# Key tiles of full height in the first attention of a four-stage kernel: a head's keys among zeros, copied strip by strip

## The chip, the cores and the metric

One NeuronCore of one Trainium2 chip runs the whole program. The metric is device time in microseconds, the median of several runs of one launch. The engines are TensorE (PE: matmuls, with weight loads as PEld), VectorE (DVE), ScalarE (ACT), GpSimd (POOL) and SyncE (SP, which issues most DMAs here). They run on their own instruction queues, each in order, and meet at semaphores.

## The reference

Tokens x are 2 x 512 rows of 512 features in float32. Four stages follow one another, each `x = layernorm(x + stage(x))`:

1. attention with 8 heads of 8 features over 512 keys of each batch,
2. a gated feed-forward (512 to 1792 to 512, silu),
3. an attention within each token, over 32 heads of 16 features,
4. a second gated feed-forward (512 to 1376 to 512).

The change is in the first:

```python
qk = (x @ Wqk_w.T + Wqk_b).reshape(b, n, H, E, 2)
q = jnp.transpose(qk[..., 0], (0, 2, 1, 3))
k = jnp.transpose(qk[..., 1], (0, 2, 1, 3))
v = (x @ Wv_w.T + Wv_b).reshape(b, n, H, E)
v = jnp.transpose(v, (0, 2, 1, 3))
scores = jnp.einsum('bhqd,bhkd->bhqk', q, k)
attn = jax.nn.softmax(scores, axis=-1) / jnp.asarray(HEAD_DIM ** 0.5, x.dtype)
out = jnp.einsum('bhsl,bhlv->bhsv', attn, v)
out = jnp.transpose(out, (0, 2, 1, 3)).reshape(b, n, H * E)
return out @ Wo_w.T + Wo_b
```

## The kernel before, in words

**Stacks.** To keep accuracy with the fast float32r matmuls, a head's 8 query or key features are written as 32 numbers: high part, low part, high part again, and room for a row maximum and constants. Four heads make 128 columns. `Kst` and `Qst` hold such stacks with tokens in partitions; `transpose_stack(n)` (L517) turns one of eight stacks (n = 4 x batch + 2 x half of the heads, + 1 for queries) on PE into a PSUM bank, and `evacuate_stack(n)` copies it to `KT[b]` or `QT[b]` in SBUF: heads in 32-partition strips, tokens along the free axis. Stack 1 is copied by DVE (L1101), all others by ACT (L902), each in one 128x512 copy.

**Groups and steps.** The four groups are (batch, half of the heads). In a group, `scores_for_max` (L550) makes 16 products of 128 queries x 512 keys, one head each; DVE takes the row maximum of each (L1111). `split_max` splits the maxima in two parts and writes them into `Qst`, PE transposes that stack again (`transpose_max`, L517), and ACT copies it over QT (`evacuate_max`, L907), so that the next product yields scores less their maximum. `scores_transposed(u, i)` (L573) makes four products of 128 keys x 256 queries for head i, u being a half of the queries in a group (u = 0 to 7); ACT takes the exponential (L915) into `PT`, and `weigh_values(u, kt)` (L593) multiplies with the values, four heads in four 32-column parts of the array. Both score products read the 32 partitions of one head alone: `rows = slice(32 * r, 32 * r + 32)`.

**The order.** It is written out by hand. PE's loop goes over the groups; in group g it has first two products for the maxima of group g + 1, the transposes of the maxima and two parts of the last unit's values, then eight steps. A step is `scores_transposed(u, i)`, with two more products for the maxima of the next group after its second and fourth matmul, then up to one part of `weigh_values` of the unit before. Between the steps stand the transposes of batch 1's stacks (n = 4 to 7, at the steps that `STACK_STEP` names), later those of the first batch's output (L610, L618), the output projection (L632) and the transposes of the normalised tokens (L643). All transposes of group work go through bank 7. PE waits before `scores_transposed` for the exponential two steps back, before an L550 for the maximum two products back, before `weigh_values(u, 0)` for the four exponentials of unit u, and before a transpose into bank 7 for the copy of what stood there. ACT goes step by step: the exponential, then what copies belong to that step (L902, output L922, oT L926, xh L931). POOL meanwhile splits weight units of the next stage into high and low parts (L476 to L480), in three portions that each wait for a group's maxima; their loads are on SP's queue.

**At the start** POOL clears small tiles and constants (L391 to L403), PE multiplies a tile of zeros twelve times (L767) and projects queries, keys and values (L509, L511). DVE copies these for batch 0 (L1086), ACT for batch 1 (L896). The 16 products of group 0 come before the loop.

**After the first attention** come the gate and up products (L491, L493, L495), whose first waits for all exponentials and for the layernorm of the first four token tiles.

Of the kernel before, what the change touches and what calls it, by code (L numbers as in the profile page):

```python
# [28 lines left out]
P = 128  # L29
B, N, D = 2, 512, 512  # L30
# [11 lines left out]
STACKS_ON_VECTOR = (1,)  # L42
STACK_STEP = {(0, 1): 4, (0, 3): 5, (1, 1): 6, (1, 3): 7}
GROUPS = 4
# [32 lines left out]
def build(nc, xT, x, wqkv, bqkv, wo, eye, eye16, units, unit_scale, b1, ffn1_scale, out):  # L77
    with ExitStack() as ctx:
# [40 lines left out]
        s0 = ExitStack()  # L119
        QT, KT, Qst, Kst, V0 = [], [], [], [], []  # L120
        for b in range(B):
            QT.append(sb(f"QT{b}", [P, 2, N], F32R, s0))
            KT.append(sb(f"KT{b}", [P, 2, N], F32R, s0))
            Qst.append(sb(f"Qst{b}", [P, TB, H0, STACK], F32R, s0))
            Kst.append(sb(f"Kst{b}", [P, TB, H0, STACK], F32R, s0))
            V0.append(sb(f"V0{b}", [P, TB, H0, 32], F32, s0))
# [75 lines left out]
        pe_S1, pe_C1 = sem("pe_S1"), sem("pe_C1")  # L202
        act_T = sem("act_T")
        act_W = sem("act_W")
        act_exp = sem("act_exp")
# [47 lines left out]
        def stack_read(n):  # L253

            if n in STACKS_ON_VECTOR:
                return dve_T, STACKS_ON_VECTOR.index(n) + 1
            return act_T, n + 1 - sum(v < n for v in STACKS_ON_VECTOR)

# [229 lines left out]
        def _(pe):  # L488
# [32 lines left out]
            def transpose_stack(n):  # L521

                b, i = divmod(n, 4)
                if n == 0:
                    pe.wait_ge(got["eye"], 16)
                if n < 2:
                    pe.wait_ge(dve_stack, n + 1)
                elif n < 4:
                    pe.wait_ge(act_qkv1, n - 1)
                else:  # L530
                    pe.wait_ge(pool_stack, i % 2 + 1)
                if n == 4:
                    pe.wait_ge(act_W, 1)
                if n > 4:
                    pe.wait_ge(*stack_read(n - 1))
                transpose_heads(stack_bank(n), (Kst, Qst)[i % 2][b], i // 2).then_inc(pe_T, 1)


            def scores_for_max(group, products):
                b, g = divmod(group, 2)  # L540
                for m in products:
                    n = 16 * group + m
                    t, r = divmod(m, 4)
                    if m == 0:
                        pe.wait_ge(*stack_read(2 * group))
                        pe.wait_ge(*stack_read(2 * group + 1))
                    if n >= 2:
                        pe.wait_ge(dve_max, n - 1)
                    rows = slice(32 * r, 32 * r + 32)
                    nc.tensor.matmul(bank[n % 2], QT[b][rows, g, t * P:(t + 1) * P], KT[b][rows, g, :],  # L550
                                     start=True, stop=True).then_inc(pe_S, 1)


            def transpose_max(group):
                b, g = divmod(group, 2)
                pe.wait_ge(dve_mparts, group + 1)
                pe.wait_ge(*((act_qkv1, 4), stack_read(7), (act_W, 2), (act_oT, 1))[group])
                transpose_heads(7, Qst[b], g).then_inc(pe_W, 1)


            def scores_transposed(u, i, products=()):
# [7 lines left out]
                if n >= 2:  # L569
                    pe.wait_ge(act_exp, n - 1)  # L570
                rows = slice(32 * i, 32 * i + 32)
                for kt in range(TB):
                    mm = nc.tensor.matmul(  # L573
                        banks[1 + n % 2][:, kt // 2, (kt % 2) * 256:(kt % 2) * 256 + 256],
                        KT[b][rows, g, kt * P:(kt + 1) * P],
                        QT[b][rows, g, half * 256:(half + 1) * 256], start=True, stop=True)
                    if kt == TB - 1:
                        mm.then_inc(pe_ST, 1)
                    if kt % 2 == 1 and products:
                        scores_for_max(u // 2 + 1, products[kt // 2:kt // 2 + 1])  # L580
# [307 lines left out]
        def _(act):  # L888
# [10 lines left out]
            def evacuate_stack(n):  # L899
                act.wait_ge(pe_T, n + 1)  # L900
                b, i = divmod(n, 4)
                nc.scalar.copy((KT, QT)[i % 2][b][:, i // 2, :], bank[stack_bank(n)]).then_inc(act_T, 1)  # L902

# [60 lines left out]
            for group in range(GROUPS):  # L964
                evacuate_max(group)
                for i in range(8):
                    u = 2 * group + i // 4
                    exponential(u, i % 4)
                    if i == 7 or (i == 2 and group):
                        evacuate_output(u - 1)  # L970
                    n = STACK_STEP.get((u, i % 4), 1)
                    if n not in STACKS_ON_VECTOR:
                        evacuate_stack(n)
                    if (u, i % 4) == (5, 3):
# [99 lines left out]
        def _(dve):  # L1074
# [23 lines left out]
            def evacuate_stack(n):  # L1098
                dve.wait_ge(pe_T, n + 1)
                b, i = divmod(n, 4)  # L1100
                nc.vector.tensor_copy((KT, QT)[i % 2][b][:, i // 2, :], bank[stack_bank(n)]).then_inc(dve_T, 1)  # L1101

# [117 lines left out]


            for t in range(TB):
                evacuate_qkv(t)
# [3 lines left out]
            for group in range(GROUPS - 1):  # L1227
                split_max(group)
                maxima(group + 1, range(2))
                for i in range(8):  # L1230
                    u = 2 * group + i // 4
                    maxima(group + 1, next_maxima(i))
                    if STACK_STEP.get((u, i % 4)) in STACKS_ON_VECTOR:
                        evacuate_stack(STACK_STEP[u, i % 4])
                    if (u, i % 4) == (5, 1):
# [219 lines left out]
```

## Time and profile before

| what | us |
|---|---|
| median of 3 runs | 602.23 |
| lowest and highest | 602.15, 604.55 |
| the profiled execution, its own time | 606.28 |
| its span, first to last instruction | 604.3 |
| PE busy in the span | 578.3 |
| POOL busy | 328.0 |
| DVE busy | 307.0 |
| ACT busy | 194.2 |

The span is shorter than the execution's own time by what lies around the instructions, 2.0 us. Busy times are from the profile's records; matmuls are pipelined, so the busy time of PE holds the overlap of one matmul's end with the next one's start. In rows, a form such as 32*128 is rows x columns of the array that a matmul uses, and 128x512 is partitions x elements of an operand. Some of the program's float32 matmuls appear as two records. PEclk is the granted TensorE clock as a share of 2.4 GHz; 0.50 is 1.2 GHz.

### The profile page before, as it was taken

How to read it: one execution, taken by the hardware profiler on the slowest of the kernel's cores; microseconds unless marked ns; L12 is line 12 of the kernel's file. 1: busy time of each engine (PE TensorE's matmuls, PEld its weight loads, DVE VectorE, ACT ScalarE, POOL GpSimd, SP SyncE). 2: the span in 40 equal slices, each digit the busy share in tenths (PEclk: the TensorE clock that was granted, in tenths of full speed). 3: DMA queues.
4: the chain of work that ended last, by engine and by line, in shares of the span. 5: the costliest groups of instructions: out<-in, count | busy, mean ns of one | idle time of the engine just before them, and what ended most of it. 6: DMA issues, size and time to landing. Idle time of an engine off the chain costs nothing.

```text
span 604.3 us, 9023 instructions
## 1 busy us (share of the span) xinstructions
PE 578.3 (96%) x3574; PEld 445.8 (74%) x3574; DVE 307.0 (51%) x455; ACT 194.2 (32%) x330; POOL 328.0 (54%) x324
## 2 busy tenths in 40 slices
PE   9989999999999999999999997999996989999996
PEld 6555455478888888888888886888885768888884
DVE  1563661647346454322002659699988345544166
ACT  1134543523222222222000011688877343333000
POOL 2164320101789757667659779256565429877611
PEclk9855765899999999999999999799999879999999
DMA  8210110000354543211112213223222003322112
GB/s 292 75 39 32 36 35 1 1 1 1 109 205 140 152 162 108 82 37 53 53 53 87 74 37 119 70 63 95 56 55 55 1 1 103 91 85 70 53 52 87
DMA packets 24700, 44.14 MB, mean 73 GB/s; under 512 B 2513, under 2 KB 5842, under 8 KB 24658
## 3 DMA queue, kind: packets, MB, share of 16 engines
q1 hardware_dynamic: 20144, 34.50, 19.6%
q10 hardware_dynamic: 4514, 9.05, 4.4%
q8 instruction: 30, 0.49, 0.3%
q14 instruction: 12, 0.10, 0.1%
HBM read 37.25 MB, written 2.10 MB: 65 GB/s over the span
## 4 chain that ended last, share of the span: by engine, by line
PE 70%; issue 13%; POOL 11%; DVE 3%; ACT 2%; POOLq 0%; DVEq 0%; ACTq 0%
PE banks L491 19%; PE banks L493 18%; PE banks L495 14%; PE banks L593 4%; PE banks L573 4%; PE banks L550 3%; PE banks L509 2%; POOL z L368 2%; POOL ring L480 2%; POOL vs L375 2%; PE banks L517 2%; DVE smax L1111 2%; POOL cT L366 1%; POOL rstd L350 1%; PE banks L632 1%
## 5 line engine op out<-in xcount | busy, mean ns | idle before, releaser
L491 PE MATMUL banks<-xh,ring 128*128 128x512 f32 x400 | 160.4, 401 | 3.7 <-issue 3.3
L493 PE MATMUL banks<-xl,ring 128*128 128x512 f32 x400 | 158.5, 396 | 1.1 <-issue 1.1
L480 POOL TENSOR_TENSOR ring<-raw,ring 128x512 fp32r<-128x512 f32 x75 | 100.9, 1345 | 5.9
L491 PEld LDWEIGHTS banks<-xh,ring 128*128 128x128 f32 x400 | 76.9, 192 | 22.0 <-issue 5.3
L493 PEld LDWEIGHTS banks<-xl,ring 128*128 128x128 f32 x400 | 76.9, 192 | 16.4 <-issue 0.5
L476 POOL TENSOR_TENSOR ring<-raw,uscale 128x512 fp32r<-128x512 f32 x42 | 44.6, 1061 | 81.6 <-PE banks L495 53.5
L495 PE MATMUL banks<-xh,ring 128*128 128x512 f32 x224 | 87.2, 389 | 0.0
L491 PE MATMUL banks<-ring,hid 128*128 128x512 f32 x184 | 71.8, 390 | 0.0
L495 PE MATMUL banks<-ring,hid 128*128 128x512 f32 x184 | 71.6, 389 | 0.0
L350 POOL TENSOR_TENSOR rstd<-mv,half 128x1 f32<-128x1 f32 x32 | 19.3, 604 | 94.3 <-DVE mv L1178 93.4
L948 ACT CAST hid<-hf 128x512 fp32r<-128x512 f32 x46 | 28.6, 621 | 113.4 <-DVE hf L1202 74.8
L1111 DVE TENSOR_REDUCE smax<-banks 128x1 f32<-128x512 f32 x64 | 41.7, 688 | 31.9 <-PE banks L550 31.6
L1214 DVE TENSOR_TENSOR hid<-hf,hid 128x512 fp32r<-128x512 f32 x46 | 40.9, 890 | 33.1 <-ACT hid L948 33.1
L1020 ACT COPY vbd<-vT 32x128 f32<-32x128 f32 x120 | 51.1, 426 | 11.8 <-DVE vT L1317 7.1
L1202 DVE TENSOR_TENSOR hf<-banks,sg 128x512 f32<-128x512 f32 x28 | 19.3, 691 | 60.1 <-PE banks L495 46.2
L495 PEld LDWEIGHTS banks<-xh,ring 128*128 128x128 f32 x224 | 42.1, 188 | 8.7
L478 POOL TENSOR_TENSOR raw<-raw,uscale 128x512 f32<-128x512 f32 x42 | 48.2, 1147 | 0.0
L1162 DVE TENSOR_TENSOR z<-banks,x_tok 128x512 f32<-128x512 f32 x16 | 11.0, 690 | 70.9 <-PE banks L495 52.0
L476 POOL TENSOR_TENSOR ring<-raw,ones 128x512 fp32r<-128x512 f32 x33 | 35.7, 1081 | 19.3 <-PE banks L493 15.4
L915 ACT ACTIVATE PT<-banks 128x1024 f32<-128x1024 f32 x32 | 32.7, 1027 | 37.2 <-PE banks L573 37.2
L931 ACT CAST xh<-banks 128x512 fp32r<-128x512 f32 x24 | 13.3, 585 | 89.6 <-PE banks L643 89.6
L491 PE MATMUL banks<-w_qkv,xh 128*128 128x512 f32 x96 | 39.4, 410 | 0.5 <-DVE kpad L1296 0.5
(127 smaller groups left out, 933.3 us busy)
## 6 DMA issues: line engine op xcount, KB each, us to landing
raw<-units SPq DMA_DIRECT2D x87, 256.0 KB, 2.6
scan<-units ACTq DMA_DIRECT2D x8, 1024.0 KB, 5.8
kbd<-kT SPq DMA_DIRECT2D x32, 128.0 KB, 2.4
x_tok<-x SPq DMA_DIRECT2D x1, 2048.0 KB, 9.5
out<-x_tok SPq DMA_DIRECT2D x8, 256.0 KB, 2.0
xT<-xT SPq DMA_DIRECT2D x4, 256.0 KB, 5.6
xT<-xT SPq DMA_DIRECT2D x2, 512.0 KB, 6.6
bias<-b SPq DMA_DIRECT2D x1, 768.0 KB, 4.4
```

Of the source, the lines that this page charges most:

```text
L350: nc.gpsimd.tensor_tensor(rstd[:, n % 2:n % 2 + 1], mv[:, n % 2, 1:2], half[:], ALU.pow)\
L476: ins = nc.gpsimd.tensor_tensor(hi, w, by, ALU.mult)
L478: ins = nc.gpsimd.tensor_tensor(w, w, by, ALU.mult)
L480: nc.gpsimd.tensor_tensor(lo, w, hi.bitcast(F32), ALU.subtract).then_inc(w_ready, 1)
L491: nc.tensor.matmul(psum, sh, mh, start=first, stop=False)
L493: mm = nc.tensor.matmul(psum, sh, ml, start=False, stop=last and sl is None)
L495: mm = nc.tensor.matmul(psum, sl, mh, start=False, stop=last)
L915: nc.scalar.activation(PT[u % 2][:, i].rearrange("p k n -> p (k n)"), banks[1 + n % 2][:].rearrange("p k n -> p (k n)"), ACT.Exp).then_inc ...
L948: nc.scalar.copy(hid(layer, j)[:, 0, b * N:(b + 1) * N], hf[:, kk % 2, :]).then_inc(act_hh, 1)
L1020: ins = nc.scalar.copy(to[:, :, g, j, 0:E1], vT[32 * g:32 * g + 32].rearrange("p e (s i) -> p s e i", i=4)[:, :, :, j])
L1111: nc.vector.tensor_reduce(smax[:, t, h:h + 1], bank[n % 2], AX.X, ALU.max, negate=True).then_inc(dve_max, 1)
L1214: tt(h[:, 1, b * N:(b + 1) * N], hf[:, kk % 2, :], h[:, 0, b * N:(b + 1) * N].bitcast(F32), ALU.subtract).then_inc(dve_hl, 1)
```

## The change

The four tiles of keys in strips (`KT`, 128x2x512 for each batch) go. Three tiles `KM` of 128x4x512 come in their place: for each head of a group a full-height slab, in which only the head's own 32 partitions hold keys and the other 96 are zero. DVE clears the three tiles at the program's start. Groups 0, 1 and 2 use tiles 0, 1 and 2, and group 3 uses tile 0 again, in which the strips stand at the same places. Both score products now take all 128 partitions of `QT` and of a slab. Strips are copied by ACT one at a time (32x512, four for a stack of keys, semaphore `act_K`): those of stacks 0 and 2 four in a row, those of stacks 4 and 6 one after each exponential of units 0 and 2. Stacks 5 and 7, queries, are copied after the first exponential of units 1 and 3. The transposes of stacks 4 to 7 move to other steps, as `STACK_STEP` says.

```diff
-STACK_STEP = {(0, 1): 4, (0, 3): 5, (1, 1): 6, (1, 3): 7}
+STACK_STEP = {(0, 0): 4, (1, 0): 5, (2, 0): 6, (3, 0): 7}
...
-        QT, KT, Qst, Kst, V0 = [], [], [], [], []
+        QT, Qst, Kst, V0 = [], [], [], []
+        KM = [sb(f"KM{i}", [P, 4, N], F32R, s0) for i in range(3)]
         for b in range(B):
             QT.append(sb(f"QT{b}", [P, 2, N], F32R, s0))
-            KT.append(sb(f"KT{b}", [P, 2, N], F32R, s0))
...
         def stack_read(n):
 
+            if n % 2 == 0:
+                return act_K, 2 * n + 4
             if n in STACKS_ON_VECTOR:
                 return dve_T, STACKS_ON_VECTOR.index(n) + 1
-            return act_T, n + 1 - sum(v < n for v in STACKS_ON_VECTOR)
+            return act_T, n // 2 + 1 - sum(v < n for v in STACKS_ON_VECTOR)
...
-                if n == 4:
-                    pe.wait_ge(act_W, 1)
-                if n > 4:
+                if n in (4, 6):
+                    pe.wait_ge(act_W, n // 2 - 1)
+                if n in (5, 7):
                     pe.wait_ge(*stack_read(n - 1))
...
                     if m == 0:
-                        pe.wait_ge(*stack_read(2 * group))
                         pe.wait_ge(*stack_read(2 * group + 1))
+                    if m < 4:
+                        pe.wait_ge(act_K, 4 * group + m + 1)
                     if n >= 2:
                         pe.wait_ge(dve_max, n - 1)
-                    rows = slice(32 * r, 32 * r + 32)
-                    nc.tensor.matmul(bank[n % 2], QT[b][rows, g, t * P:(t + 1) * P], KT[b][rows, g, :],
+                    nc.tensor.matmul(bank[n % 2], QT[b][:, g, t * P:(t + 1) * P], KM[group % 3][:, r, :],
                                      start=True, stop=True).then_inc(pe_S, 1)
...
-                pe.wait_ge(*((act_qkv1, 4), stack_read(7), (act_W, 2), (act_oT, 1))[group])
+                pe.wait_ge(*((act_qkv1, 4), stack_read(5), stack_read(7), (act_oT, 1))[group])
...
-                rows = slice(32 * i, 32 * i + 32)
                 for kt in range(TB):
                     mm = nc.tensor.matmul(
                         banks[1 + n % 2][:, kt // 2, (kt % 2) * 256:(kt % 2) * 256 + 256],
-                        KT[b][rows, g, kt * P:(kt + 1) * P],
-                        QT[b][rows, g, half * 256:(half + 1) * 256], start=True, stop=True)
+                        KM[u // 2 % 3][:, i, kt * P:(kt + 1) * P],
+                        QT[b][:, g, half * 256:(half + 1) * 256], start=True, stop=True)
...
-                nc.scalar.copy((KT, QT)[i % 2][b][:, i // 2, :], bank[stack_bank(n)]).then_inc(act_T, 1)
+                if i % 2:
+                    nc.scalar.copy(QT[b][:, i // 2, :], bank[stack_bank(n)]).then_inc(act_T, 1)
+                    return
+                for r in range(4):
+                    key_strip(n, r)
+
+            def key_strip(n, r):
+                act.wait_ge(pe_T, n + 1)
+                if r == 0 and n < 6:
+                    act.wait_ge(dve_zero, n // 2 + 1)
+                if r == 0 and n == 6:
+                    act.wait_ge(pe_ST, 8)
+                rows = slice(32 * r, 32 * r + 32)
+                nc.scalar.copy(KM[n // 2 % 3][rows, r, :], bank[stack_bank(n)][rows, :]).then_inc(act_K, 1)
...
-                    n = STACK_STEP.get((u, i % 4), 1)
-                    if n not in STACKS_ON_VECTOR:
-                        evacuate_stack(n)
+                    if u in (0, 2):
+                        key_strip(4 + u, i % 4)
+                    elif i == 4 and group < 2:
+                        evacuate_stack(5 + 2 * group)
...
+            for group in range(3):
+                nc.vector.memset(KM[group][:].bitcast(F32), 0.0).then_inc(dve_zero, 1)
             for t in range(TB):
                 evacuate_qkv(t)
```

**PE, units 0 and 1 of group 0.** Before, from the first step on (banks1 and banks2 take the scores for the exponential, banks0 those for the maxima, banks3 the transposes and the weighed values):

```order
L573 MATMUL banks1<-QT0,KT0 128x256 [waits act_W,act_T]
L573 MATMUL banks1<-QT0,KT0 128x256
L550 MATMUL banks0<-KT0,QT0 128x512 [waits dve_max]
L573 MATMUL banks1<-QT0,KT0 128x256 x2
L550 MATMUL banks0<-KT0,QT0 128x512 [waits dve_max]
L573 MATMUL banks2<-QT0,KT0 128x256 x2
L550 MATMUL banks0<-KT0,QT0 128x512 [waits dve_max]
L573 MATMUL banks2<-QT0,KT0 128x256 x2
L550 MATMUL banks0<-KT0,QT0 128x512 [waits dve_max]
L517 MATMUL banks3<-ident,Kst1 128x128 [waits act_W,pool_stack]
L517 MATMUL banks3<-ident,Kst1 128x128 x3
```

The same place of the change (L575, L553 and L520 are what L573, L550 and L517 were):

```order
L575 MATMUL banks1<-QT0,KM0 128x256 [waits act_W,act_T,act_K]
L575 MATMUL banks1<-QT0,KM0 128x256
L553 MATMUL banks0<-KM1,QT0 128x512 [waits dve_max,act_K]
L575 MATMUL banks1<-QT0,KM0 128x256 x2
L553 MATMUL banks0<-KM1,QT0 128x512 [waits dve_max,act_K]
L520 MATMUL banks3<-ident,Kst1 128x128 [waits act_W,pool_stack]
L520 MATMUL banks3<-ident,Kst1 128x128 x3
L575 MATMUL banks2<-QT0,KM0 128x256 x2
L553 MATMUL banks0<-KM1,QT0 128x512 [waits dve_max]
L575 MATMUL banks2<-QT0,KM0 128x256 x2
L553 MATMUL banks0<-KM1,QT0 128x512 [waits dve_max]
```

The transposes of stack 4 came after the second step and now come after the first, and the products wait for strips (`act_K`) in place of a whole stack.

**ACT, group 0.** Before (KT1 and QT1 are batch 1's stacks):

```order
L907 CAST QT0<-banks3 128x512 [waits pe_W]
L915 ACTIVATE PT0<-banks1 128x1024 [waits pe_ST]
L915 ACTIVATE PT0<-banks2 128x1024 [waits pe_ST]
L902 CAST KT1<-banks3 128x512 [waits pe_T]
L915 ACTIVATE PT0<-banks1 128x1024 [waits pe_ST]
L915 ACTIVATE PT0<-banks2 128x1024 [waits pe_ST]
L902 CAST QT1<-banks3 128x512 [waits pe_T]
L915 ACTIVATE PT1<-banks1 128x1024 [waits pe_ST]
L915 ACTIVATE PT1<-banks2 128x1024 [waits pe_ST]
L902 CAST KT1<-banks3 128x512 [waits pe_T]
```

And now (KM2 is the third tile of slabs; L930 is the exponential):

```order
L922 CAST QT0<-banks3 128x512 [waits pe_W]
L930 ACTIVATE PT0<-banks1 128x1024 [waits pe_ST]
L917 CAST KM2<-banks3 32x512 [waits dve_zero,pe_T]
L930 ACTIVATE PT0<-banks2 128x1024 [waits pe_ST]
L917 CAST KM2<-banks3 32x512 [waits pe_T]
L930 ACTIVATE PT0<-banks1 128x1024 [waits pe_ST]
L917 CAST KM2<-banks3 32x512 [waits pe_T]
L930 ACTIVATE PT0<-banks2 128x1024 [waits pe_ST]
L917 CAST KM2<-banks3 32x512 [waits pe_T]
L930 ACTIVATE PT1<-banks1 128x1024 [waits pe_ST]
L905 CAST QT1<-banks3 128x512 [waits pe_T]
```

One copy of 128 partitions after every second exponential has become a strip after each of four, then a copy of queries after the fifth.

## Rows read from the trace of the kernel before

**Rows 1.** The page: TensorE's granted clock in 40 equal slices, in tenths.

```profile
PEclk9855765899999999999999999799999879999999
```

**Rows 2.** Windows: stretch; its us; PE, PEld, DVE, ACT, POOL busy; PEclk; DMA share, GB/s.

```profile
20.00:34.10 14.10, 12.65 (x39) 6.42 (x38) 10.99 (x19) 1.81 (x4) 3.14 (x6) 0.70 0.00 1
35.90:55.90 20.00, 19.14 (x94) 11.68 (x94) 9.49 (x16) 10.31 (x12) 10.49 (x11) 0.50 0.15 40
55.90:74.60 18.70, 17.79 (x119) 9.15 (x118) 10.76 (x18) 9.44 (x11) 8.90 (x9) 0.68 0.15 43
74.60:98.90 24.30, 22.74 (x133) 12.32 (x129) 11.79 (x22) 10.36 (x14) 4.86 (x5) 0.57 0.08 22
98.90:111.00 12.10, 12.10 (x57) 5.68 (x57) 2.66 (x6) 2.63 (x3) 0.55 (x1) 0.50 0.01 1
111.00:124.60 13.60, 12.37 (x111) 7.07 (x109) 8.75 (x20) 8.79 (x13) 2.15 (x3) 1.00 0.01 2
```

**Rows 3.** Windows: a stretch within group 0, all engines.

```profile
46.40:53.80 7.40, 7.40 (x40) 4.43 (x36) 3.09 (x7) 2.83 (x4) 0.62 (x1) 0.50 0.01 2
```

**Rows 4.** Timeline of PE: three places (start us, us, line, operands, array form, shapes).

```profile
1.09 4.71 PE L767 MATMUL banks<-zeros 128*128 128x512 bf16 x12 [1.09 <-POOL zeros L391]
...
57.76 1.94 PE L593 MATMUL banks<-PT,V 128*32 128x256 f32 x16
...
106.09 3.78 PE L632 MATMUL banks<-w_o,oT 128*128 128x512 f32 x4
```

**Rows 5.** Chain that ended last, two steps of group 1 (start us, us, what).

```profile
69.89 0.72 PE banks L573 x2
70.62 0.43 PE banks L550 x2
71.04 0.43 PE banks L573 x2
71.47 1.01 PE banks L593 x8
72.48 1.15 PE banks L573 x4
73.63 1.01 PE banks L593 x8
```

**Rows 6.** The same chain in group 3.

```profile
115.02 0.44 PE banks L643 x4
115.45 0.67 PE banks L573 x4
116.12 0.57 PE banks L593 x8
...
117.93 0.59 PE banks L643 x4
```

**Rows 7.** The same chain in the first gate product.

```profile
126.22 0.23 PE banks L491
```

**Rows 8.** Groups of ACT by line and form (busy us, mean ns, idle before).

```profile
L1020 ACT COPY vbd<-vT 32x128 f32<-32x128 f32 x120 | 51.1, 426 | 11.8 <-DVE vT L1317 7.1 <-PE banks L758 3.3
L915 ACT ACTIVATE PT<-banks 128x1024 f32<-128x1024 f32 x32 | 32.7, 1027 | 37.2 <-PE banks L573 37.2
L922 ACT COPY OT<-banks 128x256 f32<-128x256 f32 x8 | 3.0, 370 | 1.2 <-PE banks L593 1.2
...
L902 ACT CAST KT<-banks 128x512 fp32r<-128x512 f32 x4 | 2.3, 585 | 5.9 <-PE banks L517 5.9
```

**Rows 9.** Timeline of DVE and POOL: a memset, the first evacuations, maxima.

```profile
1.78 0.70 POOL L401 MEMSET V<- 128x736 f32 x1
...
7.66 0.36 DVE L1086 COPY qkv<-banks 128x192 f32<-128x192 f32 x1 [7.66 <-PE banks L511]
...
9.67 0.36 DVE L1086 COPY qkv<-banks 128x192 f32<-128x192 f32 x1 [1.66 <-PE banks L511]
...
63.29 3.85 DVE L1111 TENSOR_REDUCE smax<-banks 128x1 f32<-128x512 f32 x6 [0.54 <-PE banks L550]
```

More of the change, by code:

```diff
@@ L203, in build @@
         act_T = sem("act_T")
+        act_K, dve_zero = sem("act_K"), sem("dve_zero")
         act_W = sem("act_W")
@@ L1100, in evacuate_stack @@
                 b, i = divmod(n, 4)
-                nc.vector.tensor_copy((KT, QT)[i % 2][b][:, i // 2, :], bank[stack_bank(n)]).then_inc(dve_T, 1)
+                nc.vector.tensor_copy(QT[b][:, i // 2, :], bank[stack_bank(n)]).then_inc(dve_T, 1)
             def maxima(group, products):
@@ L1232, in _ @@
                     maxima(group + 1, next_maxima(i))
-                    if STACK_STEP.get((u, i % 4)) in STACKS_ON_VECTOR:
-                        evacuate_stack(STACK_STEP[u, i % 4])
                     if (u, i % 4) == (5, 1):
```

## The prediction

> **What bounds the kernel now.** I read the page first. In its line of TensorE's (PE's) granted clock [rows 1] slices 3 to 7 (30 to 106 us, the first attention) stand at 5 to 7 tenths, and all but one of the others at 8 or more. Then the busy times by stage [rows 2]: from 35.9 to 111.0 us PE is busy 71.8 of 75.1 us, while VectorE (DVE), ScalarE (ACT) and GpSimd (POOL) have 34.7, 32.7 and 24.8 us of work there, and PE's granted clock is 0.50, 0.68, 0.57 and 0.50. So this part is bound by PE, and mostly by a PE at the lower of its two levels, 1.2 GHz. Only the first stretch (20.0 to 34.1 us) is paced by DVE's maxima (11.0 of 14.1 us). After 124.6 us PE is next to never idle for long and runs at 2.4 GHz; whatever the first attention gives up or costs moves all the rest along, so it reaches the end one for one.
>
> What did PE do when the clock stayed low? From 46.4 to 53.8 us it was busy 7.40 of 7.40 us, and the clock was 0.50 [rows 3]. Much of its work there are score matmuls with 32 rows of the array (L573 and L550). What ran before the clock rose is in [rows 4]: twelve full-height matmuls of a **zero** tile at the program's start (the first slice of the clock is at 9 tenths or more), sixteen L593 one after the other, with 128 rows (the next L573 quartets run at the faster pace), the 128-row L632 (1.00 from 111.0 us, [rows 2]). So full height came before each rise, and zeros count as well as data. The change makes every score matmul 128 rows high, the added rows being zeros. That is the whole argument for a rise.
>
> **What a step costs now and will cost.** A step is four L573, two L550 and, in most steps, one L593 group (8 records). At 1.2 GHz [rows 5]: 0.72 + 0.43 + 0.43 + 1.01 = 2.59 us with the two L550; without them 1.15 + 1.01 = 2.16. Two L550 alone would need 2 x 512 columns at 1.2 GHz, 0.85 us, so 0.42 of it is hidden behind L573, by matmuls in different row groups that run together. At 2.4 GHz a step without L550 takes 0.67 + 0.57 = 1.24 us [rows 6], and a 128-row matmul of 512 columns 0.23 us [rows 7]. With full height nothing runs together any more, so I add the L550 whole: 1.24 + 2 x 0.23 = **1.70 us** against 2.59. For four transposes I take 0.55, between the 0.44 and 0.59 of [rows 6]; the L593 group is 0.57.
>
> Here a rule of the Trainium skill speaks against the change. The trace shows row-group overlap worth 0.42 us per step at 1.2 GHz. TensorEngine Tiling (Array Packing), "Key Properties", says tiles of the array work in parallel, and its table puts 4 row tiles at up to 4x. By its full figure the lost overlap would eat most of the gain; the trace, where the four L573 of a step share one row group and cannot overlap with each other, shows 0.42 us.
>
> **Group by group**, PE's work at 2.4 GHz, plus waits:
>
> - Group 1 (55.9 to 74.6 us, 18.7): 16 L550 3.7, eight L573 quartets 5.4, eight L593 groups 4.6, three transposes 1.7: 15.3. ACT now does, in the first four steps, an exponential (1.03) and a strip. A strip has 32 partitions x 512; the rows of [rows 8] give 0.585 for 128x512 and 0.426 for 32x128, so fewer partitions buy nothing, and I take 0.585 (ends 0.43 and 0.7). That is 1.6 us a step against PE's 1.70, but 1.13 in the two steps without L593, and the exponential after them also waits for L922 (0.37): PE, which needs the exponential two steps back and the fourth strip before transpose 7, waits about 0.9. 16.2 us: **-2.5** (a mean clock of 0.68 says that 6.7 us of this group are at 2.4 GHz already).
> - Group 0 (35.9 to 55.9, 20.0): seven L550 pairs 3.2, L573 5.4, four L593 2.3, two transposes 1.1: 12.0. No L593 stands in its first four steps, so ACT's 1.6 us sets them: +0.9. I expect it to begin at 1.2 GHz, some 3 us: +1.0. 13.9: **-6.1**.
> - Group 2 (74.6 to 98.9, 24.3): 3.7 + 5.4 + 4.6 + four transposes (one of maxima, three for the output) 2.2 = 15.9. PE waits for DVE's normalisation, which stands behind a maximum (about one maximum, 0.6), for an exponential delayed by L922 (0.4), and before the transposes of the maxima for the copy of oT (L926): exponential 1.03, L922 0.37 and a copy of 0.585 less the L593 and transposes beside them (0.57 + 0.55), with the hops 1.0. 17.9: **-6.4**.
> - Group 3 to 111.0 (12.1, all at 1.2 GHz): transposes 0.55, two L593 1.1, two steps of 1.24, four records of L632 at half their 3.78 [rows 4], 1.9, two L573 quartets 1.3: 7.4. **-4.7**. What follows is at 2.4 GHz already and has no L550: 0.
> - The first stretch: DVE's maximum is 0.64 us [rows 9], 16 of them 10.3, and it stays the pacer; PE's clock matters for the start-to-end time only. 0, ends -1.5 and +1.5. The strips of stack 0 are used at the rate they come (0.585 each against a maximum of 0.64); L896 for the second batch slides 3 x 0.585 = 1.7 us behind them, which is covered by project0(6) and (7) and the six products before the stacks are wanted. If that cover were gone: +1.7.
> - Three zeroings of 128x2048 on DVE: no such row exists. POOL's memset of 128x736 took 0.70 us (1.95 for 2048), DVE's reduction of 512 elements 0.64 (2.6 for 2048): 5.8 to 7.7 us in all. DVE has nothing to do until 7.66 us [rows 9] and its next piece has 1.66 us of slack. 0, at worst +1.
> - The transposes 4 to 7 move from steps 1, 3, 5 and 7 (all in group 0 and 1) to 0, 4, 8 and 12: in the sums above. What the diff takes from DVE's loop never ran, since stack 1 alone is on DVE. POOL's three weight units of a group are 10.5 us of work [rows 2] and fit into 14 us as into 20; the queues of the DMAs carry nothing new.
>
> Sum: -2.5 - 6.1 - 6.4 - 4.7 = **-19.7 us**. Against the profiled execution that is 606.3 to 586.6. Its time is 4 us over the median of the three runs, which is 602.2, and the stretches at issue are early ones that both have alike, so I subtract the same from the median: 582.5, and say **583**.
>
> **Rivals.**
>
> *The clock does not rise (chance 0.08; slower).* PE keeps 1.2 GHz in the score steps, height makes no difference, and the overlap is gone: 21 steps with L550 pairs in groups 0 to 2 cost 0.43 us more, 9 us, and the waits for strips 2: 613. It decides this way if the clock follows how busy the engine is and not what fills the array. TensorE: Matmul & The Clock Gate, Part 1, has it so: the throttle goes with how busy PE has recently been. By that, the stretch of [rows 3], 7.40 us of 7.40 busy, should have been at 2.4 GHz, and the trace shows 0.50; so the rule as put does not hold here, and the chance is small. Zeros being no work to the chip is excluded by the first row of [rows 4].
>
> *The clock rises and falls (0.12).* Waits on DVE and ACT inside a step let it fall again, as it does inside groups 1 and 2 now, whose means of 0.68 and 0.57 [rows 2] lie between the levels. With half of the 75 us at either level: half the gain, 592.
>
> *ACT becomes the pacer (0.07).* Strips and exponentials form one chain with PE and every hop adds 0.2 us: eight steps of 2.2 instead of 1.7, and two transposes that wait whole exponentials, +5: 588. Against it: only eight of 32 steps have a strip.
>
> *No change (0.04).* The clock rises where it does now and little else, and the lost overlap pays for it: 602.
>
> My own case has 0.69. A measurement of this kernel can tell about 0.5% (3 us) from no change. Faster: 0.69 + 0.12 + 0.07 = 0.88; same 0.04; slower 0.08. The range goes from 577 (all waits above hidden, and the first stretch 1.5 shorter) to 592 (the half case), which leaves out the two last cases and some of the edges.
>
> **What would show it.** Right: a granted clock of 1.00 in the line of the page in nearly all of 39 to 105 us; group starts some 14, 16 and 18 us apart; step with L550 and L593 at 1.7 us; the first gate matmul (L491) at about 105 us instead of 124.6, and every later stage shifted by the same 19 to 20 us. Wrong: a clock of 0.50 with PE busy beside 128-row score matmuls (then 2.59 becomes 3.0 us per step); L575 waiting for ACT's PT in most steps (ACT as pacer); or a first DVE evacuation much later than 7.7 us.

## The result, and the profile after

The changed kernel takes 581.58 us (median of 4 runs, 580.09 to 581.78) against 602.19 us (4 runs, 601.83 to 604.55): a ratio of 0.9644, 95% interval 0.9615 to 0.9674. That is 20.6 us less, where 19.7 were forecast (583 us). A few runs fall in a slower state, with a lower mean clock: the ratios in this document leave them out, the medians do not, and the profiles of e6_zero_twice and e10_zero_four below were taken of such a run (596.42 and 613.70 us, the longest of each).

Where the time went is seen in PE's granted clock, in the row of the page that answers to [rows 1]:

```profile
PEclk9969999999999999999999998999997999999998
```

Only slice 3 is left of the five slow slices. Windows of the changed kernel, cut where the old ones of [rows 2] were cut (first score product after the copy of QT, starts of the groups, last transposes of the maxima, first gate product); columns as in [rows 2]:

```profile
36.10:50.40 14.30, 13.92 (x87) 9.82 (x87) 9.55 (x16) 10.41 (x13) 8.28 (x9) 0.86 0.22 55
50.46:66.08 15.62, 15.39 (x126) 9.63 (x125) 10.68 (x18) 12.09 (x17) 9.88 (x10) 1.00 0.17 53
66.08:83.70 17.62, 15.88 (x129) 9.97 (x128) 11.49 (x22) 10.55 (x14) 6.17 (x6) 1.00 0.11 31
83.70:103.40 19.70, 18.50 (x164) 10.97 (x164) 11.16 (x25) 11.43 (x16) 2.71 (x4) 1.00 0.00 1
103.40:579.30 475.90, 457.71 (x2942) 376.80 (x2942) 250.03 (x348) 147.33 (x268) 293.12 (x270) 0.99 0.25 76
```

PE's busy time fell with each group. The other engines' work is near what it was [rows 2], but for ACT, whose strips take it from 9.44 to 12.09 us in group 1. The groups are still nearly all PE. Group 0 went from 20.0 to 14.3 us, group 1 from 18.7 to 15.6, group 2 from 24.3 to 17.6, and from there to the first gate product from 25.7 to 19.7. A step, in the chain that ended last (compare [rows 5]; L575, L553, L595, L520 are now what L573, L550, L593, L517 were):

```profile
68.18 0.43 PE banks L575 x2
68.62 0.23 PE banks L553
68.85 0.23 PE banks L575 x2
69.08 0.24 PE banks L553
69.32 0.57 PE banks L595 x8
69.89 0.43 PE banks L575 x2
```

From 68.18 to 69.89 it is 1.71 us, against 2.59 before. L553 now takes its whole 0.23 us in the chain: nothing overlaps. What the change adds on ACT shows in its timeline in group 0 (start, us, line): exponential and strip without a gap between them.

```profile
41.96 1.03 ACT L930 ACTIVATE PT<-banks 128x1024 f32<-128x1024 f32 x1
43.02 0.58 ACT L917 CAST KM<-banks 32x512 fp32r<-32x512 f32 x1
43.62 1.03 ACT L930 ACTIVATE PT<-banks 128x1024 f32<-128x1024 f32 x1
44.67 0.58 ACT L917 CAST KM<-banks 32x512 fp32r<-32x512 f32 x1
45.27 1.02 ACT L930 ACTIVATE PT<-banks 128x1024 f32<-128x1024 f32 x1
```

And the zeroing on DVE, with the first evacuation that had to come after it (timeline of the start):

```profile
1.22 1.76 DVE L1239 MEMSET KM<- 128x2048 f32 x1 [1.22 <-PEq L1464]
3.37 1.76 DVE L1239 MEMSET KM<- 128x2048 f32 x1 [0.38 <-issue]
...
5.50 1.76 DVE L1239 MEMSET KM<- 128x2048 f32 x1 [0.37 <-issue]
...
8.14 0.36 DVE L1102 COPY qkv<-banks 128x192 f32<-128x192 f32 x1 [0.87 <-PE banks L514]
```

DVE was still idle for 0.87 us before its first evacuation. That evacuation is 0.5 us later than in [rows 9] because PE's first projection is. The start differs that much between profiles without a cause in the kernel: the same evacuation comes at 7.19 us in e9_tuned and at 8.49 us in e11_after_again, which have the same start.

A trap in these two profiles: their spans differ by 25.0 us, the medians by 20.6. The first gate product came at 124.57 us and comes at 103.46, 21.1 earlier. The other 3.9 us are behind it (479.7 against 475.8 us), in stages whose code is the same. The clock falls to 1.2 GHz at up to four places there, for about 22.6 us in all in the profile of before and 13.7 in that of the change; in the profiles of all the runs below it is between 6.9 and 22.6 us, and the time behind the first gate product between 474.3 and 479.8. So the experiments below are read by two numbers: the medians, and the time of the first gate product in the profile, which those stretches don't touch. The second comes from one profile each: it holds the start's differences (up to 1.3 us), and for the old kernel it may be late: its runs go from 597 to 607 us, and its profile is of a long one (606.28 us).

### The profile page after: what moved, and what is told of

Read it like the earlier page. It is cut to its first block, busy times and chain, and to the rows that moved or that the text cites. A ratio compares the mean times of both kernels' runs of the same rounds, so it can differ in the third digit from the quotient of the medians.

```text
span 579.3 us, 9053 instructions
## 1 busy us (share of the span) xinstructions
PE 554.2 (96%) x3574; PEld 438.1 (76%) x3574; DVE 313.5 (54%) x458; ACT 200.6 (35%) x342; POOL 329.2 (57%) x324
## 4 chain that ended last, share of the span: by engine, by line
PE 68%; issue 13%; POOL 12%; ACT 4%; DVE 3%; POOLq 0%; DVEq 0%; ACTq 0%
PE banks L494 20%; PE banks L496 19%; PE banks L498 14%; PE banks L595 3%; PE banks L575 3%; PE banks L553 2%; POOL z L371 2%; PE banks L512 2%; POOL ring L483 2%; POOL vs L378 2%; DVE smax L1127 2%; POOL cT L369 2%; POOL rstd L353 2%; POOL ring L479 1%; ACT vbd L1036 1%
## 5 line engine op out<-in xcount | busy, mean ns | idle before, releaser
L496 PEld LDWEIGHTS banks<-xl,ring 128*128 128x128 f32 x400 | 76.1, 190 | 16.2 <-issue 0.5
L1230 DVE TENSOR_TENSOR hid<-hf,hid 128x512 fp32r<-128x512 f32 x46 | 42.4, 922 | 33.1 <-ACT hid L963 33.1
L498 PEld LDWEIGHTS banks<-ring,hid 128*128 128x128 f32 x184 | 34.5, 188 | 7.2
L494 PEld LDWEIGHTS banks<-ring,hid 128*128 128x128 f32 x184 | 34.5, 188 | 7.1
```

The lines of the kernel that those rows point to most:

```text
L494: nc.tensor.matmul(psum, sh, mh, start=first, stop=False)
L496: mm = nc.tensor.matmul(psum, sh, ml, start=False, stop=last and sl is None)
L498: mm = nc.tensor.matmul(psum, sl, mh, start=False, stop=last)
L1230: tt(h[:, 1, b * N:(b + 1) * N], hf[:, kk % 2, :], h[:, 0, b * N:(b + 1) * N].bitcast(F32), ALU.subtract).then_inc(dve_hl, 1)
```

## The experiments

Theory: the score matmuls' height of 128 rows puts PE's clock up, zeros as good as data, and this is worth more than the overlap that it gives up. Rivals: the order of transposes and the strips made the gain; or any further full-height work would have done it. "Before" is the old kernel, measured beside each.

| run | median us (range) | before, beside it | ratio (95%) | first gate product, us |
|---|---|---|---|---|
| the change | 581.58 (580.09 to 581.78) | 602.19 | 0.9644 (0.9615 to 0.9674) | 103.5 |
| e1_rows32 | 599.03 (594.86 to 602.45) | 603.59 | 0.993 (0.9891 to 0.9969) | 123.4 |
| e2_max_full | 623.09 (619.70 to 625.42) | 603.59 | 1.0334 (1.0257 to 1.0411) | 146.0 |
| e3_exp_full | 616.54 (614.71 to 623.63) | 603.59 | 1.0275 (1.0182 to 1.0367) | 135.9 |
| e4_rows64 | 596.85 (590.38 to 601.10) | 603.59 | 0.9885 (0.9847 to 0.9924) | 119.2 |
| e5_old_order | 582.87 (581.98 to 583.25) | 603.70 | 0.9667 (0.9614 to 0.9719) | 105.1 |
| e6_zero_twice | 591.49 (586.70 to 596.42) | 601.52 | 0.9798 (0.9730 to 0.9867) | 114.5 |
| e7_zero_matmuls | 602.79 (597.84 to 603.95) | 603.70 | 0.9988 (0.9956 to 1.0019) | 123.9 |
| e8_spread | 579.44 (578.51 to 582.97) | 603.70 | 0.9626 (0.9582 to 0.9670) | 102.8 |
| e9_tuned | 578.98 (576.56 to 581.04) | 603.70 | 0.9607 (0.9564 to 0.9650) | 100.1 |
| e10_zero_four | 609.57 (601.10 to 613.70) | 601.52 | 1.0082 (1.0034 to 1.0130) | 133.7 |
| e11_after_again | 581.28 (579.71 to 583.11) | 601.52 | 0.9655 (0.9607 to 0.9703) | 103.8 |
| e12_warm_start | 576.60 (575.71 to 578.35) | 603.20 | 0.9584 (0.9544 to 0.9624) | 99.1 |

### Height undone, all else kept

```diff
+                    rows = slice(32 * r, 32 * r + 32)
-                    nc.tensor.matmul(bank[n % 2], QT[b][:, g, t * P:(t + 1) * P], KM[group % 3][:, r, :],
+                    nc.tensor.matmul(bank[n % 2], QT[b][rows, g, t * P:(t + 1) * P], KM[group % 3][rows, r, :],
...
+                rows = slice(32 * i, 32 * i + 32)
-                        KM[u // 2 % 3][:, i, kt * P:(kt + 1) * P],
-                        QT[b][:, g, half * 256:(half + 1) * 256], start=True, stop=True)
+                        KM[u // 2 % 3][rows, i, kt * P:(kt + 1) * P],
+                        QT[b][rows, g, half * 256:(half + 1) * 256], start=True, stop=True)
```

> The changed kernel with one thing undone: both score products read the 32 partitions of their head again (tiles, strips, zeroing and order stay). If the height of the score matmuls raised the clock: granted clock back at 0.5 to 0.7 between 40 and 105 us, first gate product about 20 us later, 601 to 606 us. If the new order and the strips made the gain: 580 to 586 us, and the clock high all the same.

The clock went back. The window 40 to 98 us of e1_rows32:

```profile
40.00:98.00 58.00, 55.25 (x325) 30.07 (x322) 30.90 (x54) 32.08 (x40) 21.15 (x20) 0.62 0.11 34
```

PE is busy 55.25 of 58.00 us at a mean clock of 0.62. The first gate product is 19.9 us later than in the change, and only 1.2 us earlier than before it. By the medians the height is worth 17.4 us (599.03 against 581.58), and the order, the strips and the rest of the change 4.6 (603.59 against 599.03; by the ratio 0.7%, with an interval of 0.3 to 1.1%, which does not hold zero). So height makes most of the gain by either number, 17 to 20 us; what is left for the rest lies between 1 and 5 us. The 599 is a little under what I expected.

This run also speaks against another reading, that the clock stays low because PE keeps turning between matmuls of different height, and not because they are low. From 39.1 to 45.4 us it has nothing but 32-row products, so no such turn, and from 40 to 45 us PE is busy 4.95 of 5.00 us; the clock is 0.50. In the change the same steps brought the rise: from 36.10 to 40.20 us PE was busy 4.10 of 4.10 us with 128 rows, at 0.50, and at 1.00 from there. The windows, e1_rows32 first, then the change (columns as in [rows 2]):

```profile
40.00:45.00 5.00, 4.95 (x21) 3.49 (x18) 4.43 (x7) 4.54 (x6) 4.68 (x5) 0.50 0.23 69
```

```profile
36.10:40.20 4.10, 4.10 (x16) 3.73 (x17) 1.70 (x3) 1.60 (x2) 3.94 (x5) 0.50 0.25 64
```

### Height for one kind of product only

Of the edit above, e2_max_full has the second half (32 rows for the products of the exponential), e3_exp_full the first half (32 rows for those of the maxima).

> Only the products for the maxima have 128 rows; those for the exponential have 32. If height raises the clock in proportion to where it is: groups 0 to 2 mostly at 2.4 GHz, group 3, which has no product for maxima, as in the kernel before; 585 to 592 us. If both kinds are needed: 598 to 604.

> Only the products for the exponential have 128 rows; those for the maxima have 32 and may overlap again where the row groups allow. If height raises the clock: all groups mostly at 2.4 GHz, 581 to 588 us, and below the change only if overlap pays more at 2.4 GHz than I think (two L550 at 0.23 us). If both kinds are needed: 598 to 604.

Both missed, and by much: half of the change is slower than none of it. The chain of e2_max_full, in a stretch at 2.4 GHz (L576 has 32 rows, L553 128):

```profile
69.04 0.43 PE banks L576 x2
69.46 0.43 PE banks L553
69.89 0.43 PE banks L576 x2
70.32 0.42 PE banks L553
70.75 0.57 PE banks L596 x8
```

The step is 2.27 us in place of 1.71, at the same clock: a pair or an L553 in the middle takes 0.43 where it took 0.23. Each change between 32 and 128 rows costs 0.2 us, and there are three more of them in a step. The clock was low for most of the attention too. It came up only at 66 to 67 us, and fell again at 76 to 78. The clock rows of the two pages, e2_max_full first:

```profile
PEclk9955855589999999999999999899999799999998
```

```profile
PEclk9855858799999999999999999799999799999998
```

TensorEngine Tiling (Array Packing) in the Trainium skill, "Key Properties", says that a change of the tiling mode drains TensorE. The trace agrees, with 0.2 us a time.

So half of the score products at 128 rows did not bring the rise at 40 us, although PE was busy 24.00 of 24.00 us from 40 to 64 us in both. Whether both kinds of product are needed for it, or whether the turns between them keep the clock low here, is not shown.

### Half height

In e4_rows64 the slices of e1_rows32 are `64 * (r // 2)` to `64 * (r // 2) + 64` (and the same with i): a head and its zero neighbour.

> Both score products have 64 rows: a head and its neighbour, whose 32 rows are zero. If the clock follows the rows in use and 64 are enough: 578 to 586 us, since some overlap returns; if 64 rows are too few in part of the stretch: clock between, 586 to 598; if only full height counts: 600 to 606.

```profile
37.00:84.00 47.00, 46.72 (x246) 26.84 (x246) 23.03 (x38) 24.71 (x32) 24.02 (x22) 0.57 0.14 40
84.80:119.00 34.20, 31.51 (x256) 18.22 (x255) 19.97 (x42) 19.61 (x26) 2.71 (x4) 1.00 0.02 8
```

PE was busy 46.72 of 47.00 us at a mean clock of 0.57. The first gate product (119.2) lies between that of 32 rows (123.4) and of 128 (103.5), nearer to the former, and 596.85 us is in the middle case of the three. The clock stayed up from 84.8 us to the end of the attention.

### The old order, with bursts of strips

```diff
-STACK_STEP = {(0, 0): 4, (1, 0): 5, (2, 0): 6, (3, 0): 7}
+STACK_STEP = {(0, 1): 4, (0, 3): 5, (1, 1): 6, (1, 3): 7}
...
-                    if u in (0, 2):
-                        key_strip(4 + u, i % 4)
-                    elif i == 4 and group < 2:
-                        evacuate_stack(5 + 2 * group)
+                    if (u, i % 4) in STACK_STEP:
+                        evacuate_stack(STACK_STEP[u, i % 4])
```

with a fourth tile in `KM`, its zeroing and the waits that go with it.

> Full height as in the change, but a fourth tile for group 3, the transposes of stacks 4 to 7 back at their old steps, and each stack's four strips copied in one burst of 2.4 us on ACT. If height is nearly all of the gain: first gate product 0 to 3 us later than the change's 103.5, 581 to 586 us. If the one-by-one order matters: the exponentials behind each burst are late and group 0 takes 16 us or more in place of 14.4, first gate product at 107 or later.

The first gate product is 1.6 us later than the change's, and the median is 582.87 us, 1.3 more. The zeroing of a fourth tile is not seen in it, since the first score product for the exponential is at 36.19 us (36.10 in the change). From there to the transposes of group 1's maxima it is 17.4 us instead of 14.9, and PE waits 1.52 us of them for ACT's copy of stack 7; group 1 is then 1.0 shorter, 14.6 instead of 15.6. So the one-by-one copies and the new steps are worth about 1.6 us by one profile, not the gain itself. The intervals of the two ratios overlap.

### Zero matmuls beside 32-row products

e7_zero_matmuls is e1_rows32 with work added that computes nothing:

```diff
+                for _ in range(2):
+                    nc.tensor.matmul(banks[1 + n % 2][:, 0, :], zeros[:, 0:P], zeros[:], start=True, stop=True)
                 rows = slice(32 * i, 32 * i + 32)
```

> The kernel of e1_rows32 (score products of 32 rows) with two matmuls of the zero tile, 128 rows x 512 columns, put before each quartet for the exponential, into the bank that the quartet then overwrites. They compute nothing. If what raises the clock is full-height work as such, zeros or not: clock near 1.00 in 45 to 105 us, though 64 matmuls are added; a step is then near 1.7 to 1.9 us and the first gate product at 106 to 112 us, 584 to 591. If the clock stays as in e1_rows32: each pair costs 0.85 us at 1.2 GHz, first gate product near 145 us, over 615.

> As e7_zero_matmuls, with four zero matmuls of full height in each step in place of two. Two left the clock at 0.50 until 65 us and it was 1.00 from then to the end of the attention. If full-height work of any content raises the clock and two were only too few: 1.00 from about 40 us on, each step 0.85 us longer than a 32-row step at 2.4 GHz (about 1.65), so 2.5 us, and the first gate product at 120 to 128 us although 128 matmuls of nothing are in front of it; 598 to 606 us. If the late rise in e7 had another cause: 0.50 until 60 us or longer, steps of 4.3 us in it, first gate product after 135.

Neither case came as put. In e7_zero_matmuls the clock stayed at 0.50 until 65 us, and was 1.00 from there to the end of the attention, where e1_rows32, with the same score products, fell back twice:

```profile
36.00:65.20 29.20, 28.65 (x129) 14.59 (x130) 10.99 (x19) 12.03 (x15) 14.94 (x15) 0.50 0.14 39
65.30:80.30 15.00, 14.51 (x111) 7.37 (x112) 9.16 (x16) 11.09 (x14) 2.77 (x4) 1.00 0.09 30
80.30:99.80 19.50, 17.55 (x143) 9.12 (x143) 11.49 (x22) 10.11 (x14) 5.50 (x5) 1.00 0.10 28
```

Its 64 added matmuls cost about as much as the clock gave back (first gate product 123.9, against 123.4; by the medians they cost 3.8 us more, 602.79 against 599.03). The rise at 65 us stands behind the transposes and the sixteen value products of group 1, as those of the old kernel and of e1_rows32 (58 us) do. With four zeros a step (e10_zero_four) the profile has the rise at 57 us, and it held, but the price was higher: 133.7. This rise is still in group 0. In front of it are 3.8 us with nothing but 128-row work (52.9 to 56.7 us: eight value products, four transposes, four zeros); in e1_rows32 the same place has the value products and the transposes alone (45.4 to 47.4 us), and the clock stayed at 0.50. So zeros held the clock up once it was up, and in e10_zero_four they stood in front of its rise and very likely had a part in it.

That profile is of the longest run of e10_zero_four; the other nine lie between 601.10 and 610.05 us, and the four shortest have a mean clock of 0.978 to 0.982. An estimate from these means: 22 to 27 us at 1.2 GHz in the whole run, of which every profile has 7 or more behind the first gate product, so at most some 20 before it, where this profile has about 31. The low stretch must have been some 10 us or more shorter in those runs, which would bear zeros out. None of them was profiled, so where the clock rose in them is **not** shown.

The kernel also gives the price of height at 2.4 GHz. Timeline of PE in e10_zero_four, one step of 32-row products behind its zeros (L579, L554 and L599 are the two kinds of score product and the values):

```profile
77.17 0.38 PE L579 MATMUL banks<-QT,KM 32*128 32x256 f32 x1
77.17 0.50 PE L554 MATMUL banks<-KM,QT 32*128 32x512 f32 x1
77.39 0.51 PE L579 MATMUL banks<-QT,KM 32*128 32x256 f32 x3
77.74 0.39 PE L554 MATMUL banks<-KM,QT 32*128 32x512 f32 x1
78.06 0.64 PE L599 MATMUL banks<-PT,V 128*32 128x256 f32 x8
78.63 1.04 PE L576 MATMUL banks<-zeros 128*128 128x512 bf16 x4
```

From 77.17 to 78.63 are 1.46 us; with full height 1.71. The chain of e1_rows32, without zeros, has such a step at 2.4 GHz too, from 60.13 to 61.60 us. Height costs 0.25 us a step at equal clock, and the clock gives 1.13 (2.59 to 1.46).

### The zeroing doubled

```diff
+                step(nc.vector.memset(KM[group][:].bitcast(F32), 0.0))
                 nc.vector.memset(KM[group][:].bitcast(F32), 0.0).then_inc(dve_zero, 1)
```

> The change with every tile cleared twice, so DVE is busy with zeros until about 13.7 us instead of 7.3. If the single zeroing is hidden with 0.9 us to spare, the double one delays the first evacuation by 5.5 us, of which the first products hide none but two of them are already made: the first score product and the first gate product 3 to 5.5 us later, 584 to 587 us. If the zeroing shares something else with the start (POOL, DMA): more than 6 us.

It cost more than the forecast 3 to 5.5 us: in the profile the first score product for the exponential is at 47.07 us instead of 36.43 (e11_after_again), and the first gate product 10.7 us later. That profile is of the longest run. The other three, 586.70 to 592.73 us, are 5 to 11 us over e11_after_again's 581.28, in the middle 9.0. The windows say why:

```profile
9.20:14.40 5.20, 0.55 (x3) 0.28 (x3) 4.33 (x5) 0.00 (x0) 0.00 (x0) 0.78 1.01 376
14.40:29.20 14.80, 14.80 (x40) 11.65 (x40) 2.09 (x6) 0.62 (x1) 0.57 (x1) 0.50 0.23 85
```

PE waited 4.65 us for DVE's first evacuation, the clock fell behind that wait, and four projections ran at 1.2 GHz (2.9 us for eight L512 records where the change takes 1.6). The single zeroing is hidden, but only just. DVE is idle for 0 to 1.25 us between it and the first evacuation in the profiles of the kernels that clear three tiles once, and in e7_zero_matmuls and e9_tuned the evacuation starts as soon as the zeroing ends. Here 6.8 us more of it cost 10.7.

### Further: where strips go, group 2, and a warm start

e8_spread: strips after exponentials 0, 2, 4, 5 of the group, the transposes of stacks 5 and 7 two steps later.

```diff
-STACK_STEP = {(0, 0): 4, (1, 0): 5, (2, 0): 6, (3, 0): 7}
+STACK_STEP = {(0, 0): 4, (1, 2): 5, (2, 0): 6, (3, 2): 7}
...
-                    if u in (0, 2):
-                        key_strip(4 + u, i % 4)
-                    elif i == 4 and group < 2:
+                    if group < 2 and i in (0, 2, 4, 5):
+                        key_strip(4 + 2 * group, (0, 2, 4, 5).index(i))
+                    elif i == 6 and group < 2:
```

> The change with the strips of stacks 4 and 6 after the first, third, fifth and sixth exponential of the group instead of the first four, and the transposes of stacks 5 and 7 two steps later. If ACT's 1.6 us a step holds up the first four steps: groups 0 and 1 together 1 to 2 us shorter (30.0 now), 579 to 581. If not: same within 0.5 us.

From the first score product for the exponential to the transposes of group 2 it is 29.9 us (36.0 to 65.9), in the change 30.5 (36.1 to 66.6): 0.6, less than expected. Of that 0.5 is in group 0 and 0.1 in group 1.

e9_tuned has in addition DVE's `normalise_output` ahead of `maxima` in steps (5, 1) and (5, 2), and ACT's `evacuate_oT(0)` ahead of `evacuate_output(4)`.

> e8_spread, and in group 2 DVE normalises the output before the maxima of its step, and ACT copies oT before the output of the next unit. The wait of PE for DVE's o_norm (about 1.5 us) and part of the one for oT (0.4 of 1.9) should go: group 2 1.5 to 2 us shorter than 17.7, 577 to 580 us. If another wait takes their place: within 0.5 us of e8_spread.

Group 2, from the transposes of its maxima to those of group 3, is 16.2 us (64.3 to 80.5) instead of 17.2 (66.6 to 83.8, and the same in e8_spread): 1.0. The expectation set 17.7 against it and was high by half a microsecond, and 1.5 to 2 us were expected.

e12_warm_start is e9_tuned with ten matmuls of zeros at full height in PE's idle time behind DVE:

```diff
                 scores_for_max(0, range(m, m + 1))
+                if m == 6:
+                    pe.wait_ge(act_qkv1, 4)
+                if m >= 6:
+                    nc.tensor.matmul(bank[7], zeros[:, 0:P], zeros[:], start=True, stop=True)
```

> e9_tuned, and one matmul of the zero tile (128 rows x 512 columns, bank 7, which nobody holds then) after each of the last ten products of group 0, where PE otherwise idles behind DVE. If zeros at full height keep the clock up: no stretch at 1.2 GHz between 5 and 100 us (6.8 to 10 us of it now), and 1 to 2 us gained between the first score product and the first gate product, 576 to 579 us. If only real work counts: the same stretch stays, and the time with it, 578 to 581.

```profile
5.00:100.00 95.00, 91.62 (x638) 59.25 (x637) 60.84 (x114) 52.12 (x74) 32.67 (x34) 1.00 0.23 72
```

The clock is 1.00 from 5 to 100 us: the low stretch (31.2 to 38.0 us in e9_tuned) is gone, and zeros did it, without a change of height since their neighbours are 128 rows high too. From the first score product for the exponential to the first gate product: 64.0 us, in e9_tuned 65.7, in the change 67.4. It is the fastest kernel, 576.60 us; its range lies wholly under that of e11_after_again (579.71 to 583.11). e8_spread and e9_tuned are faster than the change by the profile. Their medians are lower too, but their ranges overlap with those of the change.

> The change itself once more, beside the others, to see what the same kernel gives in another profile and on another visit: 579 to 584 us, first gate product at 101 to 105 us, and the stretches at the low clock after it at other places.

The change again: 581.28 us and 103.8. The low clock before the gate products stood at nearly the same place in both profiles (29.9 to 40.2 us and 30.6 to 40.9), so it is no accident of one of them. Against what I expected, the low stretches behind the first gate product stood at the same places as well.

## Why the prediction was right, and where it was off

- **What bounds.** PE at 1.2 GHz with 32-row matmuls: right, and e1_rows32 shows it to be the height (19.9 us by the first gate product, 17.4 by the medians), with everything else of the change in place. In [rows 1] two slices outside the attention stand at 7, not one as I read; nothing hangs on it.
- **Zeros as the reason for the first rise.** The first row of [rows 4] and the first slice of [rows 1] don't show it as I read them: the windows have 1.00 from 0 us on, before any matmul ran. The durations do. In the trace before the change the zero matmuls take 0.63 us each at first and 0.38 us from about 5 us on, the paces of the two levels elsewhere, with only zeros before that. So the step was right, but its evidence was another than I named.
- **A step of 1.70 us**: measured 1.71. The overlap given up at 2.4 GHz was not in the sum by itself (I added the two L550 whole); measured, it is 0.25 us a step.
- **Groups**: forecast 13.9, 16.2, 17.9 and, for the part of group 3 at the low clock, 7.4 us. The first three measured 14.3, 15.6 and 17.6. The fourth, in the change from 83.8 us to PE's wait for the exponential at 90.3, took 6.6 us. What follows to the first gate product, put at no change, went from 13.6 to 13.1. So the total of 19.7 is near the 21.1 by the profiles through small misses of both signs: group 0 was 0.4 longer than forecast, the others 0.3 to 0.8 shorter.
- **ACT's strips** pace group 0 as forecast (1.65 us from one exponential to the next). Spreading them (e8_spread) gave 0.5 us there and 0.1 in group 1, where 0.9 had been put down for the wait in each: the wait in group 1 was mis-sized.
- **The first stretch**, 0: right in the sum (36.01 and 36.10 us), but made of a start 0.5 us later, of maxima held up by ACT's strips (the third starts at 23.98 us instead of 22.85), and of maxima that kept their 0.64 us pace until about 29.9 us, where the clock fell, instead of 25.6. So that it came out at nothing was luck.
- **Zeroing** was within its bounds of 5.8 to 7.7 us: 6.0 us with its gaps, and hidden. What I had put down for a lost cover, +1 at worst, was mis-sized: e6_zero_twice shows that a wait there takes the clock with it, 10.7 us in its profile for the 6.8 of more zeroing.
- **The rise at about 39 us** came at 40.2 and stayed. The low start of group 0 was put at 1.0 us; without it (e12_warm_start) the group is 1.65 us shorter, 12.64 us against 14.29 in e9_tuned.
- **What I did not see**: that changing the height costs 0.2 us each time. It did not enter the sum, since the change raises both products together and so adds no such turn. It would have, had only one been raised: the two halves cost 3.3% (e2_max_full) and 2.75% (e3_exp_full) where I expected some 2 to 4% of gain.
- **The rivals.** "The clock does not rise" and its price (2.59 to 3.0 us a step) were not met: the clock rose at 40.2 us. e1_rows32 shows that a busy PE alone does not bring that (55.25 of 58.00 us, 0.62). That zeros count as work is shown where they hold the clock (e12_warm_start) and at the program's start, where nothing else ran before the rise. Among 32-row products two a step did not raise it early (e7_zero_matmuls), and four stood in front of an earlier rise and very likely had a part in it (e10_zero_four).

What stays open: how early the clock rises in the shorter runs of e10_zero_four, why half of the products at full height did not raise it (e2_max_full, e3_exp_full), and what exactly the chip counts. That would need another series with the same kernel and other amounts of zeros.

## What to carry to other kernels

Read the granted clock of a stretch beside PE's busy time: busy and slow together meant here that the matmuls filled too few rows of the array, and zero-padding their contraction to 128 rows was worth more than the overlap of row groups (here 1.13 us of clock against 0.25 us of overlap in a step). Raise all neighbours together, since each change of height costs time (0.2 us here). Where PE must idle behind another engine, matmuls of zeros at the height of their neighbours can hold the clock for the work behind (e12_warm_start, 1.65 us in group 0).

## What the hardware showed that was not expected

- Turning between matmuls of 32 and 128 rows: 0.2 us each at 2.4 GHz (pieces of 0.43 us instead of 0.23).
- A wait of PE of 4.65 us at the start cost 10.7 us in that profile, since some 15 us of work behind it ran at 0.50; by the other runs 5 to 11.
- Ahead of the loop, where PE waits for DVE's maxima, the clock fell between 25.6 and 27.7 us in the profiles with products for the maxima of 32 rows, and between 29.9 and 32.0 us in those with 64 or 128 rows and no added zeros, e2_max_full with 128 rows for these products alone among them. e6_zero_twice, whose start is another, is left out of this.
- The twelve zero matmuls at the start take 4.1 to 5.3 us in all, by when the clock rises among them: after some seven of them in e9_tuned, after all twelve in e1_rows32.
- 64 full-height matmuls of zeros, added to e1_rows32, moved the first gate product by 0.5 us and the median by 3.8: most of their cost came back in clock.
- An ACT copy of 32x512 takes 0.58 us, the same as of 128x512 [rows 8].
